# A decoder layer on eight cores: the stretch ahead of the cross-attention loop is reordered

## The diff under test

Everything up to the cross loop is reordered; the loop and all behind it stay.

- Loads: the mask goes behind the key weights; `pq`, `po`, `wq`, `wk` are issued by ScalarE; the context goes behind `pv`.
- First norm: one addition of epsilon and one inverse root for both halves.
- Warm-up: 44 filler matmuls on a memset tile instead of 26 on the identity, 6 more behind the first transposes, 24 more behind the folds and ahead of the second norm's transpose.
- The mask is rounded on GpSimd. The key weights are split in halves: ScalarE rounds each half, VectorE subtracts the first, GpSimd the second.
- `logits(0)` stands ahead of `self_k(3)`; `values` stands ahead of `logits(3)`; within `logits` the two row halves alternate.
- The diagonal (product, gap, exponential, weights) comes in two halves, behind the logits, in banks of its own.
- `keys_hi` is rounded on ScalarE instead of VectorE; `ctx_hi` is rounded after the maxima; `ctx_lo` comes in two pieces.

The core of the diff:

```diff
 # SyncE
             load(x_got, ...)
+            load(pk_got, w_pk[:, :], pk)
             load(mask_got, mask_in[:, :], mask)
-            load(pk_got, w_pk[:, :], pk)
-            load(pq_got, w_pq[:, :], pq)
-            load(ctx_got, ctx_raw[:, 0:SK], ctx_t)
...
             load(pv_got, w_pv[:, :], pv)
+            load(ctx_got, ctx_raw[:, 0:SK], ctx_t)
             load(wo_got, ...)
             load(wv_got, ...)
-            load(po_got, ...)
             load(keys_got, ...)
-            load(wq_got, w_wq[:, :], wq)
-            load(wk_got, w_wk[:, :, :], wk_t)
 # GpSimd
-                inverse_root(t, t)
-            pool.wait_ge(pkhi_done, 1)
-            pool.tensor_tensor(pk_lo[:, 0:HV // 2], ...)
+            inverse_root(0, 2)
+            pool.wait_ge(mask_got, 16)
+            pool.tensor_copy(mask_b[:, :, :], mask_in ... broadcast).then_inc(mask_done, 1)
+            pool.wait_ge(pkhi_done, 2)
+            pool.tensor_tensor(pk_lo[:, HV // 2:HV], ...).then_inc(pklo_pool, 1)
...
 # TensorE
-            for _k in range(WARM):
-                pe.matmul(ps_t[1][:, 0:P], ident_b[:, :], ident_b[:, :], start=True, stop=True)
+            def stay_warm(n):
+                for _k in range(n):
+                    pe.matmul(ps_t[1][:, 0:P], warm[:, :], warm[:, :], start=True, stop=True)
+            pe.wait_ge(warm_done, 1)
+            stay_warm(WARM)
...
+            stay_warm(LEAD_WARM)
...
             self_k(2)
-            self_k(3)
             logits(0)
+            self_k(3)
             logits(1)
             logits(2)
-            diagonal(0)
-            logits(3)
-            diagonal(1)
-            pe.wait_ge(es_done, 12)
-            pe.transpose(ps_s[:, 3, 0:P], w_wq[:, 0:P], ident[:, :]).then_inc(wqt_mm, 1)
             values(0)
-            pe.wait_ge(gap_done, 1)
             values(1)
+            pe.wait_ge(es_done, 4)
+            logits(3)
+            pe.wait_ge(es_done, 8)
+            pe.transpose(WQ_TURN, w_wq[:, 0:P], ident[:, :]).then_inc(wqt_mm, 1)
+            diagonal(0)
+            pe.wait_ge(wqt_cp, 1)
+            diagonal(1)
-            for g in range(GROUPS - 1):
-                turn_self(g)
+            pe.wait_ge(es_done, 12)
+            turn_self(0)
+            turn_self(1)
+            pe.wait_ge(gap_done, 1)
             project_self(0)
+            project_self(1)
+            turn_self(2)
+            project_self(2)
             pe.wait_ge(es_done, H)
-            turn_self(GROUPS - 1)
-            for g in range(1, GROUPS):
-                mm = project_self(g)
+            turn_self(3)
+            mm = project_self(3)
...
             fold_values(4, 5)
+            stay_warm(TURN_WARM)
 # ScalarE
+            load(pq_got, ...); load(po_got, ...); load(wq_got, ...); load(wk_got, ...)
+            act.activation(spare[:, :], spare[:, :], ACT.Exp)
+            round_keys_weight(0); round_q(0); round_keys_weight(1); round_k(0); round_q(1); round_k(1)
+            round_k(2); keep_q(0); exp_self(0, 0..3); round_k(3); keep_q(1)
+            exp_self(1, 0..3); exp_self(2, 0..3); exp_diagonal(0); exp_self(3, 0..2)
+            exp_diagonal(1); exp_self(3, 3)
...
             copy_vo(4, NP - 1, 1)
+            act.wait_ge(keys_got, 32)
+            act.activation(keys_hi[...], keys_raw[...], ACT.Copy).then_inc(keyshi_done, 1)
             round_queries(2)
 # VectorE
+            rest_q(0); rest_k(0); rest_q(1); rest_k(1); maxima_self(0, 0); maxima_self(0, 1); rest_k(2); rest_k(3)
...
+            diagonal_gap(0); invert_sums(0..8); weights(0..8); weigh_values(0); weigh_values(1)
+            diagonal_gap(1); invert_sums(8..12); weights(8..12); weigh_values(2)
+            invert_sums(12..16); weights(12..16); weigh_values(3)
...
-            dve.wait_ge(keys_got, 32)
-            dve.tensor_copy(keys_hi[...], keys_raw[...]).then_inc(keyshi_done, 1)
```

More of the change, by code:

```diff
@@ L76, in decoder_layer @@
         mask_b = sb("mask_b", [P, 2, SQ], BF16)
+        warm = sb("warm", [P, P], BF16)
         nhalf = sb("nhalf", [P, 2])
@@ L203, in turned_bank @@
         def turned_bank(g):
-            return (ps_s[:, 0, :], ps_s[:, 1, :], ps_s[:, 2, :], ps_zy[:, 0, :])[g]
+            return (ps_s[:, 2, :], ps_s[:, 3, :], ps_t[0][:, :], ps_zy[:, 0, :])[g]
         def up_bank(c):
@@ L216, in chunk_width @@
             return CUTS[c + 1] - CUTS[c]
-        WARM = 26
+        WARM, LEAD_WARM, TURN_WARM = 44, 6, 24
+        DIAG = ps_s[:, 0, 0:H], ps_s[:, 1, 0:H]
+        Y_SELF = ps_s[:, 0, 0:P]
+        WQ_TURN = ps_s[:, 1, 0:P]
         FIRST_ORDER = (2, 0, 1, 3)
@@ L294, in _ @@
             pool.wait_ge(identb_done, 1)
-            for t in range(2):
-                inverse_root(t, t)
-            pool.wait_ge(pkhi_done, 1)
-            pool.tensor_tensor(pk_lo[:, 0:HV // 2], w_pk[:, 0:HV // 2], pk_hi[:, 0:HV // 2].bitcast(F32),
-                               ALU.subtract).then_inc(pklo_done, 1)
-            pool.wait_ge(pklo_done, 1)
+            inverse_root(0, 2)
+            pool.wait_ge(mask_got, 16)
+            pool.tensor_copy(mask_b[:, :, :], mask_in[:, :].unsqueeze(1).broadcast_to([P, 2, SQ])).then_inc(mask_done, 1)
+            pool.wait_ge(mask_done, 1)
+            pool.wait_ge(pkhi_done, 2)
+            pool.tensor_tensor(pk_lo[:, HV // 2:HV], w_pk[:, HV // 2:HV], pk_hi[:, HV // 2:HV].bitcast(F32),
+                               ALU.subtract).then_inc(pklo_pool, 1)
+            pool.wait_ge(pklo_pool, 1)
             then(pool.memset(head_ones[:, :], 0.0))
@@ L326, in _ @@
                 pool.wait_ge(ksown_done, k + 1)
+            for k in range(2):
+                half = slice(k * NP // 2, (k + 1) * NP // 2)
                 pool.wait_ge(qsown_done, k + 1)
@@ L333, in _ @@
             pool.wait_ge(ctxhi_done, 1)
[L334 to L337, removed]
+            for k, cols in enumerate((slice(0, 2 * BANK), slice(2 * BANK, SKP))):
+                pool.tensor_tensor(ctx_lo[:, cols], ctx_raw[:, cols], ctx_hi[:, cols].bitcast(F32),
+                                   ALU.subtract).then_inc(ctx_split, 1)
+                pool.wait_ge(ctx_split, k + 1)
+            inverse_root(1)
             then(pool.memset(ones[:, :], 1.0))
@@ L424, in self_k, with logits, diagonal, values @@
                 mm.then_inc(ks_mm, 1)
+            def logits(g):
+                banks = logit_bank(g)
+                for a in range(2):
+                    mask_logits(banks[:, a])
+                for j in range(2):
+                    p = 2 * g + j
+                    for q, k, last in ((qs_hi, ks_hi, False), (qs_hi, ks_lo, False), (qs_lo, ks_hi, j == 1)):
+                        for a in range(2):
+                            rows = slice(a * DK, (a + 1) * DK)
+                            mm = pe.matmul(banks[:, a, j, :], q[rows, p, :], k[rows, p, :], start=False, stop=last)
+                            if last:
+                                mm.then_inc(logit_mm, 1)
+            def diagonal(k):
+                pe.wait_ge(ones_done, 1)
+                pe.wait_ge(prod_done, k + 1)
+                for p in range(k * NP // 2, (k + 1) * NP // 2):
+                    mm = pe.matmul(DIAG[k][:, 2 * p:2 * p + 2], qk_prod[:, p, :], head_ones[:, :], start=True, stop=True)
+                mm.then_inc(diag_mm, 1)
+            def values(n):
+                pe.wait_ge(qslo_done, n + 1)
+                pe.wait_ge(qsown_done, n + 1)
+                pe.matmul(ps_t[n][:, :], xt0[:, :], w_pv[:, n * BANK:(n + 1) * BANK], start=True,
+                          stop=True).then_inc(vs_mm, 1)
             pe.wait_ge(pq_got, 16)
@@ L429, in _ @@
             self_q(1)
-            pe.wait_ge(xslo_done, 1)
+            pe.wait_ge(pkhi_done, 1)
+            pe.wait_ge(xslo_done, 2)
             pe.wait_ge(pklo_done, 1)
@@ L433, in _ @@
             self_k(1)
-            pe.wait_ge(pklo_dve, 1)
+            pe.wait_ge(pklo_pool, 1)
             self_k(2)
-            self_k(3)
[L438 to L451, removed]
+            pe.wait_ge(mask_done, 1)
             pe.wait_ge(qslo_done, 1)
@@ L460, in _ @@
             logits(2)
[L462 to L470, removed]
-            diagonal(0)
-            logits(3)
-            diagonal(1)
-            def values(n):
-                pe.matmul(ps_t[n][:, :], xt0[:, 0:P], w_pv[:, n * BANK:(n + 1) * BANK], start=True,
-                          stop=True).then_inc(vs_mm, 1)
-            pe.wait_ge(es_done, 12)
-            pe.wait_ge(wq_got, 16)
-            pe.transpose(ps_s[:, 3, 0:P], w_wq[:, 0:P], ident[:, :]).then_inc(wqt_mm, 1)
             pe.wait_ge(pv_got, 16)
             values(0)
-            pe.wait_ge(gap_done, 1)
             values(1)
+            pe.wait_ge(es_done, 4)
+            logits(3)
+            pe.wait_ge(es_done, 8)
+            pe.wait_ge(wq_got, 16)
+            pe.transpose(WQ_TURN, w_wq[:, 0:P], ident[:, :]).then_inc(wqt_mm, 1)
+            diagonal(0)
+            pe.wait_ge(wqt_cp, 1)
+            diagonal(1)
```

(136 more changed lines are left out.)

25 lines of the change are left out of this document (10 added, 15 removed).

## What the kernel has to compute

```python
def attn(x):                       # self-attention; x is already normalised
    Q, K, V = x @ P_q, x @ P_k, x @ P_v              # per head
    logits = Q K^T * 8, causal mask
    w = softmax(logits)
    o = einsum('bhmm,bhmv->bhmv', w, V)              # only the diagonal of w weighs V
    return einsum('bhmv,hdv->bmd', o, P_o)
def xattn(q_in, ctx):
    q, k, v = q_in @ Wq + bq, ctx @ Wk + bk, ctx @ Wv + bv
    out = softmax(q k^T / 8) v @ Wo + bo + q_in
    return layernorm(out) * gamma + beta
x = x + attn(layernorm(x))
x = x + xattn(layernorm(x), ctx)
x = x + ffn(layernorm(x))          # silu(x wg) * (x wu) @ wd, hidden 384
```

## Where the time went without the edit

| | before |
|---|---|
| time, median of 3 | 167.63 us (167.47 to 168.06) |
| span of the profiled execution, slowest core | 165.7 us (cores 162.2 to 165.7) |
| TensorE (PE) busy | 152.2 us, 92% |
| VectorE (DVE) busy | 111.2 us, 67% |
| ScalarE (ACT) busy | 96.5 us, 58% |
| GpSimd (POOL) busy | 28.2 us, 17% |
| mean granted TensorE clock, cores | 0.948 to 0.979 |
| loads | 6.89 MB read |

### Its profile

One profiled execution on the slowest core, in us unless ns is written; L12 is line 12 of the kernel. 1 busy time (PEld: TensorE's weight loads), 2 busy tenths in 40 slices (PEclk: granted clock), 3 DMA queues, 4 the chain that ended last, 5 costly groups with the idle time before them and its releaser, 6 DMA issues.

```text
span 165.7 us, 3648 instructions; the slowest of 8 cores (162.2 to 165.7 us)
## 1 busy us (share of the span) xinstructions
PE 152.2 (92%) x1059; PEld 133.9 (81%) x1059; DVE 111.2 (67%) x284; ACT 96.5 (58%) x272; POOL 28.2 (17%) x39
## 2 busy tenths in 40 slices
PE   3559999998698899999999999999999999999874
PEld 3359777767597687999999999999999999999443
DVE  0345863343987886888977977977977877845532
ACT  0534875323618678677677668668659659664001
POOL 2241678002998200000000000000000000000110
PEclk9965996559999999999999999999999999999999
DMA  4889988100000000000000000000000000000000
GB/s 76 235 285 298 276 213 241 51 0 0 4 0 0 0 0 4 2 0 6 0 0 0 6 0 0 4 0 2 4 0 2 0 4 0 0 4 0 2 0 16
DMA packets 6848, 7.18 MB, mean 43 GB/s; under 512 B 749, under 2 KB 5934, under 8 KB 6830
## 3 DMA queue, kind: packets, MB, share of 16 engines
q1 hardware_dynamic: 6830, 6.96, 15.1%
HBM read 6.89 MB, written 0.07 MB: 42 GB/s over the span
## 4 chain that ended last, share of the span: by engine, by line
PE 80%; DVE 6%; DMA 4%; issue 4%; ACT 2%; POOL 1%; SPq 1%; DVEq 0%; ACTq 0%; POOLq 0%
PE ps_zy L590 19%; PE ps_t L580 14%; PE ps_s L567 7%; PE ps_s L571 7%; PE ps_s L568 7%; DMA w_pq<-in_pq 4%; PE ps_s L590 3%; PE ps_t L413 2%; PE ps_t L478 2%; PE ps_zy L616 2%; PE ps_t L468 2%; PE ps_zy L448 1%; PE ps_s L506 1%; PE ps_s L448 1%; ACT probs L831 1%
## 5 line engine op out<-in xcount | busy, mean ns | idle before, releaser
L842 ACT ACTIVATE pt_hi<-ps_t 128x512 fp32r<-128x512 f32 x64 | 33.1, 517 | 26.3 <-PE ps_t L580 25.3
L1050 DVE TENSOR_REDUCE mx<-ps_s 128x1 f32<-128x288 f32 (+1 forms) x64 | 35.4, 571 | 14.4 <-PE ps_s L571 14.3
L1078 DVE TENSOR_TENSOR pt_lo<-ps_t,pt_hi 128x512 fp32r<-128x512 f32 x64 | 36.3, 583 | 3.7 <-ACT pt_hi L842 3.5
L831 ACT ACTIVATE probs<-ps_s,ebias 128x512 f32<-128x512 f32 (+1 forms) x64 | 37.7, 593 | 0.7 <-DVE ebias L1069 0.6
L580 PE MATMUL ps_t<-ident,probs 128*128 128x128 f32 (+1 forms) x208 | 33.4, 273 | 0.4 <-ACT probs L831 0.4
L580 PEld LDWEIGHTS ps_t<-ident,probs 128*128 128x128 f32 (+1 forms) x208 | 24.8, 140 | 3.7 <-issue 1.1
L567 PE MATMUL ps_s<-ctx_hi,qf_hi 128*128 128x288 f32 (+1 forms) x64 | 25.9, 404 | 0.9 <-ACT probs L831 0.9
L590 PE MATMUL ps_zy<-pt_hi,keys_hi 128*128 128x256 f32 (+1 forms) x91 | 26.3, 289 | 0.0
L590 PE MATMUL ps_zy<-pt_lo,keys_hi 128*128 128x256 f32 (+1 forms) x91 | 26.0, 286 | 0.0
L590 PE MATMUL ps_zy<-pt_hi,keys_lo 128*128 128x256 f32 (+1 forms) x91 | 25.4, 280 | 0.0
L571 PE MATMUL ps_s<-ctx_hi,qf_lo 128*128 128x288 f32 (+1 forms) x64 | 22.2, 347 | 1.5 <-DVE qf_lo L1035 1.5
(11 more groups left out here) (192 smaller groups left out, 243.0 us busy)
## 6 DMA issues: line engine op xcount, KB each, us to landing
ctx_raw<-in_ctx_t SPq DMA_DIRECT2D x1, 800.5 KB, 9.4
keys_raw<-in_ctx_k SPq DMA_DIRECT2D x1, 768.0 KB
w_pk<-in_pk SPq DMA_DIRECT2D x1, 512.0 KB, 5.8
w_pq<-in_pq SPq DMA_DIRECT2D x1, 512.0 KB, 7.2
w_pv<-in_pv SPq DMA_DIRECT2D x1, 512.0 KB, 9.0
w_wo<-in_wo SPq DMA_DIRECT2D x1, 512.0 KB, 10.9
w_wv<-in_wv_t SPq DMA_DIRECT2D x1, 512.0 KB, 11.3
w_po<-in_po SPq DMA_DIRECT2D x1, 512.0 KB, 11.1
```

Of the source, the lines that this page charges most:

```text
L831: act.activation(probs[:, u % 2, CUTS[c]:CUTS[c + 1]], ps_s[:, c, 0:w], ACT.Exp, bias=ebias[:, u:u + 1], scale=TEMP, accum_out=sums[:, u, ...
L842: act.activation(hi, src, ACT.Copy).then_inc(pthi_done, 1)
L1050: return dve.tensor_reduce(mx[:, u, c:c + 1], ps_s[:, c, 0:chunk_width(c)], AX.X, ALU.max)
L1078: dve.tensor_tensor(lo, src, hi.bitcast(F32), ALU.subtract).then_inc(ptlo_done, 1)
```

## Timing with the edit

Slower: a run takes 7.3% more time than it did.

The changed kernel takes 180.02 us (178.75 to 180.88) against 167.81 us for the kernel before: ratio 1.0727, 95% interval 1.0677 to 1.0776. It is slower by 12 us; 158.6 us was forecast.

What follows compares the result with a forecast made beforehand. Before the cross loop no engine was taken as throughput-bound: the front is a chain of waits. Terms 7 + 3 + 1.3 gave 11.3 us, less 2.3, leaving 9.0 us: likeliest 158.6 us, range 155.5 to 162.5.

Steps and rivals of the forecast that it cites:

- A queue of their own brings the query weights about 1 us sooner: First loads: query weights, landing at 9.74 us behind other transfers, get their own queue; about 1 us with shared bandwidth.
- Fillers have the clock up for the query projections, which halves them: Front, 16 query projections: filler matmuls raise the clock from 0.50 beforehand, halving their 3.75 us; about 1.9 us.
- ScalarE then runs nearly without gaps from key weights at about 9 us, and the last exponential ends near 25.5 us, 7 us sooner: Self-attention softmax: logits start at the first key quarter; last exponential at 25.5 not 32.5, 7 us including the first two terms.
- Three us from last exponential to add instead of six: Last exponential to residual add: values and half the diagonal are ready ahead, so 3 us instead of 6.
- The keys' rounding leaves VectorE, 1.3 us: Chain before the cross loop: the 1.28 us spent rounding the context keys goes to ScalarE.
- 2.3 us for the clock and the fillers: Deduction: TensorE idles among exponentials, its clock may fall, and 24 slow fillers precede the second norm's transpose; 2.3 us.
- The named way to end slower, 168.5 us: Early cross work: clock stays at 0.50, doubling 8.78 us of TensorE time, query path gains nothing; slower given 0.04.

## Review

### Why the prediction was wrong

The forecast was 158.6 us, faster by 9 us; the kernel became slower by 12 us, 180.02 against 167.81 (ratio 1.0727). The main cause is not the new order of the loads. It is what the reordering does behind the first softmax exponential, in two ways. GpSimd's subtractions now run beside small VectorE instructions on the chain and block them: a product on 8 columns took 2.12 us instead of 0.17, the bias of the first head 3.20 instead of 0.16. And TensorE has new pauses, after which its clock falls to 0.50 for the work up to the loop, the new fillers included: time at 0.50 rose from 13.1 to 28.4 us in the mean of the cores.

Runs that altered just that show it. Rounding the context keys earlier, so that GpSimd is nearly done subtracting for their rest when VectorE computes the first bias, gave 5.8 us back (ratio 1.0381). Holding the subtraction for the context's rest until the self-attention's values were weighed gave 3.3 us (1.0529). Taking out the 24 fillers ahead of the second norm gave 3.1 us (1.0540). All three together, with that keys' subtraction also moved ahead of another GpSimd product, left 1.0211. On the otherwise unaltered change, more fillers in TensorE's pauses between the diagonal and the end of the self-attention projection gave 4.9 us (1.0433). With the first three together, the diagonal's exponentials moved to the end and the pauses filled, the kernel took 166.38 us, ratio 0.9933 (0.9908 to 0.9957): the whole loss is gone, and 0.7 per cent is gained. The order of the logits was not put back by itself.

Step by step:

- *A queue of their own brings the query weights about 1 us sooner.* They landed at 4.9 us instead of 9.74, much sooner than forecast, but the step counted the shared bandwidth for the query weights alone and not for what stands in the other queue. On the slowest core key weights landed 10.9 us after their issue (5.8 before), the mask 13.3 (3.4) and the tokens 4.0 (2.7; up to 6.7 on other cores). The mask's rounding stands ahead of the second half of the key weights in GpSimd's list, so that half waited for it there. The query projections end at 13.4 us in the mean of the cores, as before, and the first exponential starts at 19.5 instead of 19.0. Still, this is a small part of the loss: with all loads put back the kernel took 178.28 us, 1.3 us less by ratio. The Trainium skill, page "DMA: Bandwidth & Descriptors", section "Queues, rings and completion order", says that each DMA engine goes round between the queues it has work for; that the transfers on the first queue slowed down as those on the second sped up agrees with that.
- *Fillers have the clock up for the query projections, which halves them.* True on one core of eight, the slowest: 2.02 us instead of 3.75. There it bought nothing, since the key weights landed 2 us after the projections ended. On the other seven the tokens came so late that TensorE idled for 1.8 to 4.5 us behind its fillers; the clock fell, and the projections took 3.0 to 3.7 us.
- *ScalarE then runs nearly without gaps from key weights at about 9 us, and the last exponential ends near 25.5 us, 7 us sooner.* This is the step that failed most. The last exponential ended at 37.5 us on the slowest core; in the mean it started 3.5 us later than before. Of the 12 us that it missed, 3.5 are the key weights, which landed at 12.5 us there. The work was sized rightly: from then on ScalarE was busy for 13.2 us, where the forecast had about 14. That it would run nearly without gaps was wrong: it waited for another 11.8 us, 3.6 for key projections, 3.2 for maxima and 5.0 for the diagonal, whose exponentials stand among the last group's. These wait for a gap that waits on VectorE for the rounding of the context and then, for the second half, for the 2.12 us product. With the two waits on GpSimd removed and the late fillers out, moving the diagonal's exponentials behind the others started the last softmax exponential 2.2 us earlier and the residual add only 0.6 us, without a change in time. So the path up to the add ran through the diagonal, not through ScalarE.
- *Three us from last exponential to add instead of six.* It took 7.2 us on the slowest core (37.54 to 44.78). At 0.50 eight projections take 2.05 us and two of four 1.2 each, but the clock is only part of it: in the kernel of 166.38 us, at a clock of 1.00 on its slowest core, it still took 4.9 us there from the last exponential of any kind to the add (36.08 to 40.98), and 6.7 from the last softmax exponential. Two groups of values are still turned, copied and projected one behind the other.
- *The keys' rounding leaves VectorE, 1.3 us.* The scores do follow 1.5 us sooner on the query path. But ScalarE rounds the keys later, so GpSimd's 3.4 us subtraction moved under the bias, which then took 3.2 us instead of 0.16 (before the change the end of the same subtraction had cost the instruction ahead of it 1.0 us, 1.18 instead of 0.22).
- *2.3 us for the clock and the fillers.* Seen, and far too small. The pauses cost about 5 us and the fillers 3, measured one at a time on the changed kernel. The named way to end slower, 168.5 us, was of this kind but put the low clock in another place: it has the clock stay at 0.50 over the first ten microseconds of cross work, where it was at 0.95 again (50 to 60 us on the slowest core); it was at 0.50 before that, from 35 to 50 us. And it had neither of the two waits on GpSimd.

The losses overlap: the three alterations one at a time sum to 7.3 per cent, as much as the whole loss, and together gave 5.2. No single one is the whole of the 12 us. The gain did not come either: in the profiled execution of the kernel of 166.38 us, with the waits and the clock put right, the residual add still starts at 38.6 us in the mean, against 37.1 before the change, so the terms for loads, early clock, exponentials and values together brought nothing there; its 0.7 per cent come from behind the second norm's transpose. Left open is how early the first exponential could start, which in that kernel lay between 18.2 and 23.4 us by core, with key weights that took 13.05 us to land on the slowest; a mask ahead of the key weights, with the two queues kept, was not tried, and the loads were put back only on the changed kernel, not on that one.

### What to carry to other kernels

Before work is moved between engines or in their lists, write down what GpSimd runs at the moment of each small VectorE instruction with two SBUF operands: a GpSimd subtraction off the critical path that slid under such an instruction put its whole remaining time on the path, twice here (2.1 and 3.2 us). When a stage gets shorter in matmuls, look at the granted clock of what follows, not at the matmuls alone. Here 56 fillers in the pauses ahead of the clock's fall gave 5 us, and 24 behind it, ahead of an instruction that all wait for, cost 3. The second load queue moved bandwidth to its own transfers (query weights 7.2 to 3.8 us) and took it from those that the first one carries (key weights 5.8 to 10.9), so what is needed first must be counted over both. Read more cores than the slowest: what holds there (projections at full clock) held on one of eight.

### What the runs showed of the hardware

- A VectorE product on 8 columns, 0.17 us alone, took 2.12 us beside a GpSimd subtraction and ended within 0.02 us of it; a one-column bias took 3.20 us instead of 0.16 in the same way. Beside the same kind of subtraction an addition with one operand in PSUM took 0.15 us.
- On the slowest core of the changed kernel the clock fell to 0.50 at about 34 us, just behind TensorE's longest pause since 28 us, 1.8 us between the diagonal's halves, and stayed there from 35 to 50 us. In the last kernel that pause and three shorter ones are filled: from there to the loop the clock stayed at 1.00 on seven of eight cores, where without these fillers it fell on all eight.
- The 44 fillers at the start did not keep the clock up where TensorE then idled for 1.8 to 4.5 us: on those seven cores the query projections took 3.0 to 3.7 us, mostly at 0.50. After 1.3 us of idling, on the eighth, they took 2.0.
- One program showed both levels on different cores in one execution: 162.0 us of span on a core that ran at 1.00 from 35 us on, 169.3 on one that stayed at 0.50 up to 45 us and beyond. Of these 7.3 us, 2.5 were there before the clocks parted, at the first exponential.
